# A one-hot row gather on TensorE: 128 contraction lines at once, or two groups of 64

## The chip, the cores and the metric

The kernel runs on all 8 cores of one Trainium2 chip, and every core runs the same program on its own share. The metric is the device time of the slowest core in microseconds (us); smaller is better. The profile shown is that of the slowest core, core 7.

## The reference, cut to what matters

One layer: `x + attention(LN(x)) + ffn(LN(x))` for 8 sequences of 1024 tokens of 256 features. Everything is dense work but one part, a grouped expert product over the tokens that a router picks:

```python
routed_in = xf[flat_idx]                     # 2 experts per token, 8 experts
routed_in = routed_in * weights.reshape(-1, 1)
h = silu(_grouped_mm(routed_in, w1, counts)) * _grouped_mm(routed_in, w3, counts)
routed_out = _grouped_mm(h, w2, counts)
out = shared.at[flat_idx].add(routed_out)
```

`flat_idx` holds expert numbers, 0 to 7. So only rows 0 to 7 of the flattened input are ever gathered, each scaled by a router weight of its own, and only rows 0 to 7 of the output receive a sum. A scaled copy `w * x_r` of row `r` goes to the expert in whose stretch of the sorted list it falls, and with `a = x_r @ w1`, `b = x_r @ w3` the hidden row is `silu(w * a) * (w * b)`.

## The kernel before, in words

Core `i` computes sequence `i` of the dense part, and of the routed part the output row `i`. Every core runs the router over all 8192 tokens. The tokens lie in 64 tiles of 128 (`NTT` = 64), in four chunks of 16 tiles (`CT` = 16, `NCH` = 4).

For its one row a core has `a` for all 8 experts (8 x 128 numbers, `HID` = 128) and, for each token tile, a matrix `ws` of 128 tokens x 32 columns (`SLOT` = 32): column `e` of the first 8 holds the token's weight if its copy goes to expert `e`, and zero otherwise; the next 8 hold what rounding took from these weights, the third 8 the weights again. `a_parts`, transposed, gives the 32 lines that these columns meet: `a` rounded, `a` rounded once more, and the rest of `a`. So `ws @ a` for a token tile picks the right expert's row and scales it, in rounded operands (type `f32r`, one pass per product) that keep the precision. Then `silu`, then `ws.T @ silu(...)` sums over the tokens.

The end of the program, from L1039 on, is this routed part. Its steps by engine:

- VectorE (DVE) `weights(q)`, L774 to L791, makes `ws` of chunk `q` in four operations (L779, L784, L786, L790).
- TensorE (PE) `weight_transposes(q)`, L1044 to L1052, waits for them and turns them, four token tiles per 128x128 transpose: 4 slots x 32 columns become 128 contraction lines. The result, four groups of four tiles, stands in one PSUM bank (`p_wst`).
- ScalarE (ACT), L446, for chunk 0, and `copy_weights(q)` on DVE, L793 to L795, for the others, copy it to SBUF as `ws_t[q]`, rounded.
- PE `gather(n)`, L1054 to L1066: eight token tiles. Two products (`j` = 0, 1) take 128 contraction lines (4 tiles x 32) as weights, and as moving operand `a_blk`, 128 lines x 512 columns, block diagonal: lines of slot `t` hold `a` in the columns of block `t` and zeros elsewhere. So one product gives 128 tokens x (4 tiles x 128). The two products fill the two banks of `z[n % 2]` (banks 6 and 7, or 4 and 5).
- ACT, L451, applies `silu` to both banks at once, 1024 columns, into `s_rows`, for n = 0 to 7.
- PE `reduce(n)`, L1068 to L1078: eight products of 128 tokens x 32 columns by 128 columns, in float32 (each stands as two matrix multiplies in the trace), four at a time in four column groups of the array, summed over all n in `p_acc`.

PE's order of these steps is written out by hand at the end of its program:

```python
weight_transposes(0)
d_part(3, [1])
gather(0)
gather(1)
weight_transposes(1)
for n in range(NTT // 8):
    if n + 2 < NTT // 8:
        gather(n + 2)
    if n in (0, 2):
        weight_transposes(n // 2 + 2)
    reduce(n)
```

DVE's order is written out too: `weights(0)`, `weights(1)`, `copy_weights(1)`, `weights(2)`, `copy_weights(2)`, `weights(3)`, `copy_weights(3)`, then the additions of the dense part's results to `own` (`add_parts` L493 and L496, `add_o` L503, `add_d` L511), and then L819, which copies `p_acc` for the last products of the routed part (L1095, L1024) and the output row (L824). Each engine runs its instructions in the order of its program. `gather(n)` waits for `ws_t` of its chunk `n // 2` and, from n = 2 on, for the `silu` of n - 2; `reduce(n)` waits for the `silu` of n. `keep_clock` products on `ones` (L921) write to an unused place.

Of the kernel before, what the change touches and what calls it, by code (L numbers as in the profile page):

```python
# [4 lines left out]
P = 128  # L5
CORES = 8
DIM = 256
# [3 lines left out]
TILE = 512  # L11
# [6 lines left out]
E, GRP, HID = 8, 4, 128  # L18
QTR = DIM // 4
SLOT = 32  # L20
# [16 lines left out]
ROW_BUFS = 4  # L37
# [10 lines left out]
def build(nc, x_t, x_own, x_row, small, w_up, w_down, w_o, w1, w2, w3, identity, consts, out_own, out_row):  # L48
    f32, f32r, bf16, i32 = mybir.dt.float32, mybir.dt.float32r, mybir.dt.bfloat16, mybir.dt.int32
    ALU = mybir.AluOpType  # L50
    ACT = mybir.ActivationFunctionType
    AX = mybir.AxisListType
    V, G, A, T = nc.vector, nc.gpsimd, nc.scalar, nc.tensor
# [8 lines left out]
    with ctx:  # L62
        def sb(name, shape, dt=f32):
            return ctx.enter_context(nc.sbuf_tensor(name, shape, dt))
# [11 lines left out]
        s_rows = xt[:, 0, 2 * CHUNK:4 * CHUNK].rearrange("p (u n) -> p u n", u=ROW_BUFS)  # L76
# [101 lines left out]
        ws_t = [ws_tr_sb[:, q, :] for q in range(NCH)]  # L178
# [5 lines left out]
        a_h = sb("a_h", [P, E], f32r)  # L184
        a_parts = sb("a_parts", [P, 4, 4, E])
        b_f = sb("b_f", [P, E])
        a_blk = sb("a_blk", [P, 4, HID], f32r)
        acc_sb = sb("acc_sb", [P, HID])

        pairs = [ctx.enter_context(nc.psum_tensor("pair%d" % i, [P, 1024], f32)) for i in range(4)]  # L190
# [10 lines left out]
        p_a, p_y, p_acc = bank[7][:, 0:HID], bank[1][:, 0:QTR], bank[1][:, P:P + HID]  # L201
        p_count = bank[0][:, 0:P]
        p_wst = bank[0]
        z = [pairs[3], pairs[2]]
# [125 lines left out]
        def _(act):  # L330
# [106 lines left out]
            drain_o(2)  # L437
            act.wait_ge(a_tr, 1)
            for t in range(4):
                A.activation(a_blk[SLOT * t:SLOT * t + SLOT, t, :], p_a[SLOT * t:SLOT * t + SLOT, :], ACT.Copy)\  # L440
                    .then_inc(a_ready, 1)

            drain_d(2)
# [383 lines left out]
        def _(pe):  # L827
# [98 lines left out]
            for k in range(KC):  # L926
                last = T.matmul(p_wg, avg[:, :], wg[:, k, :], start=(k == 0), stop=(k == KC - 1))
# [24 lines left out]
            for k in range(KC):  # L952
                last = T.transpose(p_row[:, k * E:k * E + E], row_n[:, k * P:(k + 1) * P], ident[0:E, 0:E])
# [30 lines left out]
            for k in range(KC):  # L984
                for c in range(4):
                    last = T.matmul(p_s[SLOT * c:SLOT * c + SLOT, :], row_x[:, k, :], wup[:, k, c * P:(c + 1) * P],
                                    start=(k == 0), stop=(k == KC - 1))
# [15 lines left out]
            for k in range(KC):  # L1003
                for c in range(4):
                    w = (w1_sb, w3_sb)[c // 2]
                    last = T.matmul(p_ab[SLOT * c:SLOT * c + SLOT, :], row_x[:, k, :],  # L1006
                                    w[:, k, 4 * (c % 2):4 * (c % 2) + 4, :].rearrange("p g h -> p (g h)"),
                                    start=(k == 0), stop=(k == KC - 1))
# [4 lines left out]
            for g in range(4):  # L1013
                last = T.transpose(p_ab_t[:, g * P:(g + 1) * P], ab_sb[:, g * P:(g + 1) * P], ident)
# [7 lines left out]
            def quarters(w, weights, start, stop):  # L1022
                for c in range(4):
                    last = T.matmul(p_y[SLOT * c:SLOT * c + w.shape[1], :], w, weights[:, c * QTR:(c + 1) * QTR],  # L1024
                                    start=start, stop=stop)
                return last
# [5 lines left out]
            for k in range(KC):  # L1032
                last = quarters(row_en[:, k, :], wo[:, k, :], False, k == KC - 1)
# [4 lines left out]
            for q in range(NCH):  # L1038
                last = T.matmul(p_count, ones_b[:, :], picked[:, CT * q:CT * q + CT, :].rearrange("p t e -> p (t e)"),  # L1039
                                start=(q == 0), stop=(q == NCH - 1))  # L1040
# [13 lines left out]
            def gather(n):  # L1054

                q = n // 2
                pe.wait_ge(ws_sb, q + 1)
                if n == 0:
                    pe.wait_ge(a_ready, 4)
                if n >= 2:  # L1060
                    pe.wait_ge(row_act_ready, n - 1)
                for j in range(2):
                    at = (2 * n + j) % 4
                    last = T.matmul(z[n % 2][:, j * TILE:(j + 1) * TILE], ws_t[q][:, at * P:(at + 1) * P],  # L1064
                                    a_blk[:, :, :].rearrange("p t h -> p (t h)"), start=True, stop=True)
                last.then_inc(gathered, 1)  # L1066

            def reduce(n):  # L1068

                pe.wait_ge(row_act_ready, n + 1)  # L1070
                if n == 0:
                    pe.wait_ge(row_added, 1)
                for j in range(8):
                    c = j % 4
                    last = T.matmul(p_acc[SLOT * c:SLOT * c + SLOT, :], ws[:, 8 * n + j, :],  # L1075
                                    s_rows[:, n % ROW_BUFS, j * HID:(j + 1) * HID],
                                    start=(n == 0 and j < 4), stop=(n == NTT // 8 - 1 and j >= 4))
                last.then_inc(reduced, 1)  # L1078

# [11 lines that stand above are left out]
# [8 lines left out]
            for g in range(E):  # L1099
                last = quarters(h_row[:, g:g + 1], w2_sb[:, g, :], g == 0, g == E - 1)  # L1100
# [85 lines left out]
```

## Time and profile before

| what | us |
|---|---|
| time of the kernel before, median of 3 runs | 85.11 (84.68 to 86.1) |
| time of the profiled execution | 84.5 |
| span of that execution on its slowest core, first to last instruction | 82.7 |
| spans of the 8 cores | 81.5 to 82.7 |

The profiled execution took 1.8 us more than its span, for what lies around the first and the last instruction. It is the one from which all durations below come. In the trace a matrix multiply stands with its modelled end, so that products which follow each other closely overlap in the rows; the pace of a series is the distance between two starts. PEld rows are the loads of the stationary operand. A row can join several instructions of one line: it gives the start of the first, the time to the end of the last, and their number after the x. A note in brackets is the idle time of the engine before the row and what ended it; "issue" stands for a wait that no semaphore in the trace explains.

### The profile page before, as it was taken

How to read it: one execution, taken by the hardware profiler on the slowest of the kernel's cores; microseconds unless marked ns; L12 is line 12 of the kernel's file. 1: busy time of each engine (PE TensorE's matmuls, PEld its weight loads, DVE VectorE, ACT ScalarE, POOL GpSimd, SP SyncE). 2: the span in 40 equal slices, each digit the busy share in tenths (PEclk: the TensorE clock that was granted, in tenths of full speed). 3: DMA queues.
4: the chain of work that ended last, by engine and by line, in shares of the span. 5: the costliest groups of instructions: out<-in, count | busy, mean ns of one | idle time of the engine just before them, and what ended most of it. 6: DMA issues, size and time to landing. Idle time of an engine off the chain costs nothing.

```text
span 82.7 us, 1890 instructions; the slowest of 8 cores (81.5 to 82.7 us)
## 1 busy us (share of the span) xinstructions
PE 73.9 (89%) x742; PEld 47.7 (58%) x742; DVE 58.0 (70%) x197; ACT 46.4 (56%) x65; POOL 9.8 (12%) x30
## 2 busy tenths in 40 slices
PE   3999499999979999999999999996995949999880
PEld 3998376553634544535538882784883716656560
DVE  2078993299993689999998999995029286599710
ACT  0335552999923999960856924267200993858000
POOL 6005763000000006100002000024000000000000
PEclk9999999999999999999999999999999999999999
DMA  0899999999999998799998000000000000003730
GB/s 17 213 213 271 340 301 277 333 353 366 359 315 317 349 307 320 183 256 234 285 291 309 8 0 0 0 0 0 8 0 4 0 0 0 0 0 109 279 135 1
DMA packets 4681, 13.96 MB, mean 169 GB/s; under 512 B 568, under 2 KB 832, under 8 KB 4544
## 3 DMA queue, kind: packets, MB, share of 16 engines
q1 hardware_dynamic: 4216, 13.63, 53.2%
q10 hardware_dynamic: 456, 0.21, 1.0%
q8 instruction: 6, 0.10, 0.5%
q14 instruction: 3, 0.02, 0.1%
HBM read 12.79 MB, written 1.05 MB: 167 GB/s over the span
## 4 chain that ended last, share of the span: by engine, by line
PE 59%; DVE 22%; DMA 6%; issue 3%; ACT 3%; POOL 2%; POOLq 0%; SPq 0%; DVEq 0%
PE pair L842 16%; PE pair L899 15%; PE pair L854 10%; DMA own<-x_own 6%; DVE e_sb L483 6%; DVE xt L516 3%; PE pair L1064 3%; PE pair L1050 3%; DVE own L496 2%; PE pair L1006 2%; DVE own L493 2%; PE pair L1024 2%; PE pair L833 2%; PE pair L921 1%; PE pair L1075 1%
## 5 line engine op out<-in xcount | busy, mean ns | idle before, releaser
L842 PE MATMUL pair<-xnt,wup 128*128 128x512 f32 x32 | 16.0, 611 | 0.0
L921 PE MATMUL pair<-ones 128*128 128x128 f32 x54 | 9.0, 327 | 1.3 <-DVE ones_b L700 1.3
L451 ACT ACTIVATE xt<-pair 128x1024 f32<-128x1024 f32 x8 | 8.1, 1025 | 2.6 <-PE pair L1064 2.6
L921 PEld LDWEIGHTS pair<-ones 128*128 128x128 f32 x54 | 8.2, 236 | 1.5 <-DVE ones_b L700 1.3
L842 PEld LDWEIGHTS pair<-xnt,wup 128*128 128x128 f32 x32 | 5.3, 189 | 5.0 <-issue 4.9
L899 PE MATMUL pair<-wdn,xn 128*128 128x256 f32 x32 | 8.1, 391 | 0.0
L899 PE MATMUL pair<-wo,e_sb 128*128 128x256 f32 x32 | 7.7, 382 | 0.0
L350 ACT ACTIVATE sq_b<-xt 128x2048 f32<-128x2048 f32 x4 | 7.4, 1902 | 0.0
L854 PE MATMUL pair<-xt,wgx 128*32 128x256 f32 x112 | 7.4, 382 | 0.0
L899 PEld LDWEIGHTS pair<-wdn,xn 128*128 128x128 f32 x32 | 5.7, 190 | 1.6 <-issue 0.8
L899 PEld LDWEIGHTS pair<-wo,e_sb 128*128 128x128 f32 x32 | 5.9, 190 | 0.9 <-issue 0.2
L1064 PE MATMUL pair<-a_blk,ws_tr_sb 128*128 128x512 f32 x16 | 5.6, 440 | 0.8 <-DVE ws_tr_sb L795 0.8
L350 ACT ACTIVATE sq<-xt 128x2048 f32<-128x2048 f32 x3 | 5.6, 1906 | 0.0
L854 PEld LDWEIGHTS pair<-xt,wgx 128*32 128x32 f32 x112 | 3.3, 109 | 3.4 <-issue 1.5
L1075 PE MATMUL pair<-xt,ws 128*32 128x128 f32 x128 | 4.9, 278 | 0.1
L795 DVE CAST ws_tr_sb<-pair 128x512 fp32r<-128x512 f32 x3 | 2.1, 691 | 3.5 <-PE pair L1050 3.5
L361 ACT ACTIVATE l_sb<-pair 128x512 f32<-128x512 f32 x2 | 1.2, 598 | 5.9 <-PE pair L854 5.9
L1075 PEld LDWEIGHTS pair<-xt,ws 128*32 128x32 f32 x128 | 3.1, 109 | 2.2 <-ACT xt L451 1.1
L854 PE MATMUL pair<-sq_b,wsq 128*32 128x256 f32 x64 | 4.2, 380 | 0.0
L413 ACT ACTIVATE xt<-pair 128x512 f32<-128x512 f32 x3 | 1.8, 598 | 3.7 <-PE pair L899 3.7
L373 ACT ACTIVATE xn<-own,shift,rstd 128x256 f32<-128x256 f32 x4 | 2.2, 595 | 3.0 <-POOL shift L302 3.0
L1050 PE MATMUL pair<-ident,ws 128*128 128x128 f32 x16 | 2.5, 279 | 1.4 <-DVE ws L790 1.4
(178 smaller groups left out, 128.5 us busy)
## 6 DMA issues: line engine op xcount, KB each, us to landing
xt<-x_t SPq DMA_DIRECT2D x7, 1024.0 KB, 17.4
xt<-w SPq DMA_DIRECT2D x4, 512.0 KB, 7.0
own<-x_own SPq DMA_DIRECT2D x4, 256.0 KB, 5.5
sq<-w SPq DMA_DIRECT2D x1, 1024.0 KB, 11.4
out_own<-own SPq DMA_DIRECT2D x4, 256.0 KB
wup<-w_up SPq DMA_DIRECT2D x1, 512.0 KB, 7.7
wdn<-w_down SPq DMA_DIRECT2D x1, 256.0 KB, 20.8
wo<-w_o SPq DMA_DIRECT2D x1, 256.0 KB, 17.7
```

Source lines behind the costliest of these rows:

```text
L350: A.activation(sq_of[a][:, :, h * HALF:h * HALF + HALF], xt[:, :, HALF * j:HALF * j + HALF], ACT.Square).then_inc(sq_ready, 1)
L373: A.activation(xn[:, t, :], own[:, t, :], ACT.Identity, bias=shift[:, t:t + 1], scale=rstd[:, t:t + 1]).then_inc(xn_ready[i], 1)
L451: A.activation(s_rows[:, n % ROW_BUFS, :], z[n % 2][:, :], ACT.Silu).then_inc(row_act_ready, 1)
L483: V.tensor_tensor_scan(e_sb[:, k, TILE * i:TILE * i + TILE], lam[:, k:k + 1].to_broadcast([P, TILE]), xnt[:, i, k, :], start, ALU.mult, AL ...
L516: V.scalar_tensor_tensor(e_sq[:, k, :], e_sb[:, k, :], c_sq[:, k:k + 1], e_sb[:, k, :], ALU.mult, ALU.mult).then_inc(esq_ready, 1)
L842: last = T.matmul(up[i][2 * m + n], wup[:, k, cols], xnt[:, i, k, :], start=(k == 0), stop=(k == KC - 1))
L854: last = T.matmul(to[:, halves, :], w[:, SLOT * slot:SLOT * slot + SLOT], groups[:, c, halves, :], start=(start and j == 0), stop=(stop an ...
L899: last = T.matmul(bank_of[:, t * DIM:(t + 1) * DIM], rows_of(t, k), w[:, k, :], start=(k == 0), stop=(k == KC - 1))
L921: T.matmul(bank[6][:, 0:P], ones[:, :], ones[:, :], start=True, stop=True)
L1050: last = T.transpose(p_wst[:, j * P:(j + 1) * P], ws[:, t:t + 4, :].rearrange("p t r -> p (t r)"), ident)
L1064: last = T.matmul(z[n % 2][:, j * TILE:(j + 1) * TILE], ws_t[q][:, at * P:(at + 1) * P], a_blk[:, :, :].rearrange("p t h -> p (t h)"), sta ...
L1075: last = T.matmul(p_acc[SLOT * c:SLOT * c + SLOT, :], ws[:, 8 * n + j, :], s_rows[:, n % ROW_BUFS, j * HID:(j + 1) * HID], start=(n == 0 a ...
```

## The change

Each product of the gather is cut in two by its contraction lines. Slots 0 and 1 (lines 0 to 63) and slots 2 and 3 (lines 64 to 127) each have a product of their own, with 256 moving columns in place of 512. `a_blk` is two blocks wide: slots `t` and `t + 2` share the columns of block `t % 2`, in other lines. The product of lines 0 to 63 writes the first bank of `z[n % 2]`, that of lines 64 to 127 the second, and they are issued in turn: `j` = 0 for both groups, then `j` = 1. The blocks of 128 columns stand in another order in `z` and `s_rows`, and `reduce` picks them accordingly.

```diff
-        a_blk = sb("a_blk", [P, 4, HID], f32r)
+        a_blk = sb("a_blk", [P, 2, HID], f32r)
...
-                A.activation(a_blk[SLOT * t:SLOT * t + SLOT, t, :], p_a[SLOT * t:SLOT * t + SLOT, :], ACT.Copy)\
+                A.activation(a_blk[SLOT * t:SLOT * t + SLOT, t % 2, :], p_a[SLOT * t:SLOT * t + SLOT, :], ACT.Copy)\
                     .then_inc(a_ready, 1)
...
                 for j in range(2):
                     at = (2 * n + j) % 4
-                    last = T.matmul(z[n % 2][:, j * TILE:(j + 1) * TILE], ws_t[q][:, at * P:(at + 1) * P],
-                                    a_blk[:, :, :].rearrange("p t h -> p (t h)"), start=True, stop=True)
+                    for u in range(2):
+                        rows_u = slice(2 * SLOT * u, 2 * SLOT * u + 2 * SLOT)
+                        last = T.matmul(z[n % 2][:, u * TILE + j * DIM:u * TILE + (j + 1) * DIM],
+                                        ws_t[q][rows_u, at * P:(at + 1) * P],
+                                        a_blk[rows_u, :, :].rearrange("p t h -> p (t h)"), start=True, stop=True)
                 last.then_inc(gathered, 1)
...
                 for j in range(8):
                     c = j % 4
+                    at = 4 * (j % 4 // 2) + 2 * (j // 4) + j % 2
                     last = T.matmul(p_acc[SLOT * c:SLOT * c + SLOT, :], ws[:, 8 * n + j, :],
-                                    s_rows[:, n % ROW_BUFS, j * HID:(j + 1) * HID],
+                                    s_rows[:, n % ROW_BUFS, at * HID:(at + 1) * HID],
```

The order of the steps stays; ACT, DVE and the DMA queue have the same instructions in the same order, and POOL's early clearing of `a_blk` has half the columns. On PE the first place that matters is the first two gathers, between the last dense product (L899) and the transposes of chunk 1 (L1050). `pair` are the PSUM tiles (pair 3 and pair 2 are the two `z`); lines with - are those before, with + those now; L1066 is now the line of the gather's products.

```order
 L899 MATMUL pair1<-wdn,xn 128x256 x2
-L1064 MATMUL pair3<-a_blk,ws_tr_sb 128x512 x2
-L1064 MATMUL pair2<-a_blk,ws_tr_sb 128x512 x2
+L1066 MATMUL pair3<-a_blk,ws_tr_sb 128x256 x4
+L1066 MATMUL pair2<-a_blk,ws_tr_sb 128x256 x4
 L1050 MATMUL pair0<-ident,ws 128x128 x4
```

Four products of 512 columns have become eight of 256, between the same neighbours.

The second place is on PE too: the gathers of n = 3 and n = 4, around the reduce of n = 1, ahead of the transposes of chunk 3. L1079 is now the line of the reduce.

```order
-L1075 MATMUL pair0<-xt,ws 32x128 x8
-L1064 MATMUL pair2<-a_blk,ws_tr_sb 128x512 x2
-L1075 MATMUL pair0<-xt,ws 32x128 x8
-L1064 MATMUL pair3<-a_blk,ws_tr_sb 128x512 x2
+L1079 MATMUL pair0<-xt,ws 32x128 x8
+L1066 MATMUL pair2<-a_blk,ws_tr_sb 128x256 x4
+L1079 MATMUL pair0<-xt,ws 32x128 x8
+L1066 MATMUL pair3<-a_blk,ws_tr_sb 128x256 x4
 L1050 MATMUL pair0<-ident,ws 128x128 x4
```

Nothing has moved past anything: each gather has four products in place of two.

## Rows read from the trace of the kernel before

**Rows 1.** The page: busy us (share of the span) and instructions; PE's granted clock

```profile
PE 73.9 (89%) x742; PEld 47.7 (58%) x742; DVE 58.0 (70%) x197; ACT 46.4 (56%) x65; POOL 9.8 (12%) x30
...
PEclk9999999999999999999999999999999999999999
```

**Rows 2.** The chain that ended last, in order of time: start us, us, what

```profile
69.54 0.65 PE pair L1064 x2
...
78.04 0.21 DVE acc_sb L819
```

**Rows 3.** Timeline, from the last dense product to the second copy: columns as described above

```profile
63.85 1.03 PE L899 MATMUL pair<-wdn,xn 128*128 128x256 f32 x4
64.70 0.77 PEld L1064 LDWEIGHTS pair<-a_blk,ws_tr_sb 128*128 128x128 f32 x4 [0.22 <-ACT ws_tr_sb L446]
64.70 1.20 PE L1064 MATMUL pair<-a_blk,ws_tr_sb 128*128 128x512 f32 x4
65.74 0.60 PE L1050 MATMUL pair<-ident,ws 128*128 128x128 f32 x4
66.37 0.69 DVE L795 CAST ws_tr_sb<-pair 128x512 fp32r<-128x512 f32 x1 [1.75 <-PE pair L1050]
```

**Rows 4.** Timeline of two narrow windows inside the first two gathers, PE alone

```profile
65.04 0.63 PE L1064 MATMUL pair<-a_blk,ws_tr_sb 128*128 128x512 f32 x2
...
65.27 0.62 PE L1064 MATMUL pair<-a_blk,ws_tr_sb 128*128 128x512 f32 x2
```

**Rows 5.** Timeline from chunk 2's transposes to chunk 3's copy

```profile
68.31 0.42 PEld L1050 LDWEIGHTS pair<-ident,ws 128*128 128x128 f32 x4 [0.89 <-DVE ws L790]
68.89 0.38 PEld L1075 LDWEIGHTS pair<-xt,ws 128*32 128x32 f32 x16 [0.17 <-issue]
68.90 0.64 PE L1075 MATMUL pair<-xt,ws 128*32 128x128 f32 x16
69.00 0.69 DVE L795 CAST ws_tr_sb<-pair 128x512 fp32r<-128x512 f32 x1 [0.75 <-PE pair L1050]
69.47 0.30 PEld L1064 LDWEIGHTS pair<-a_blk,ws_tr_sb 128*128 128x128 f32 x2 [0.20 <-issue]
70.12 0.38 PEld L1075 LDWEIGHTS pair<-xt,ws 128*32 128x32 f32 x16 [0.35 <-issue]
70.23 1.03 ACT L451 ACTIVATE xt<-pair 128x1024 f32<-128x1024 f32 x1 [1.32 <-PE pair L1064]
70.59 0.28 DVE L790 TENSOR_TENSOR ws<-hot,row_wl 128x128 f32<-128x128 f32 x1
70.69 0.30 PEld L1064 LDWEIGHTS pair<-a_blk,ws_tr_sb 128*128 128x128 f32 x2 [0.20 <-issue]
71.91 0.69 DVE L795 CAST ws_tr_sb<-pair 128x512 fp32r<-128x512 f32 x1 [1.03 <-PE pair L1050]
```

**Rows 6.** Timeline of the end, from chunk 3's copy to the copy of the sum

```profile
72.52 1.22 DVE L493 TENSOR_TENSOR own<-own,xt 128x1024 f32<-128x1024 f32 x1
...
75.63 1.03 ACT L451 ACTIVATE xt<-pair 128x1024 f32<-128x1024 f32 x1 [0.21 <-PE pair L1064]
...
77.28 0.71 PE L921 MATMUL pair<-ones 128*128 128x128 f32 x4
...
77.96 0.28 DVE L819 COPY acc_sb<-pair 128x128 f32<-128x128 f32 x1
```

**Rows 7.** Timeline around the only product of 64 lines

```profile
46.31 0.27 PE L995 MATMUL pair<-ident,row_h 64*128 64x64 f32 x1
46.51 0.51 PEld L899 LDWEIGHTS pair<-wdn,xn 128*128 128x128 f32 x3
```

**Rows 8.** Groups from 60 us on, shapes apart: busy us, mean ns, idle before

```profile
L1075 PE MATMUL pair<-xt,ws 128*32 128x128 f32 x128 | 4.9, 278 | 0.1
...
L1064 PEld LDWEIGHTS pair<-a_blk,ws_tr_sb 128*128 128x128 f32 x16 | 2.5, 188 | 2.3 <-DVE ws_tr_sb L795 1.0 <-issue 1.0 <-ACT ws_tr_sb L446 0.2
L899 PE MATMUL pair<-wdn,xn 128*128 128x256 f32 x8 | 2.1, 386 | 0.0
```

## The prediction

> **What bounds the kernel now.** I read the page first: PE is busy 89% of the span and its granted clock is at the full level, 2.4 GHz, in every slice [rows 1]. That says little about the gather, which lies in the last fifth of the program. So I took the chain that ended last. The gather's products stand on it several times, one gather at 0.65 us [rows 2], but its later part is DVE's, up to the copy of the sum at 78.04. Then the timeline of that part.
>
> Its beginning: the first two gathers, from 64.70, are four products back to back; the transposes of chunk 1 follow at 65.74 and DVE's copy of them at 66.37 [rows 3]. That copy starts DVE's series: weights of chunk 2, which the transposes at 68.31 wait for, copy at 69.00, weights of chunk 3 until 70.59 + 0.28 = 70.87, copy of chunk 3 at 71.91 after 1.03 us of waiting for PE [rows 5]. From there DVE works without a wait, through the additions to `own` (no row of it has an idle note), until it copies the sum at 77.96 [rows 6]. PE's last reduce was over by then: a clock product starts at 77.28. So what sets the end is when DVE gets chunk 3's transposes. A gather on PE counts as far as it stands ahead of the copy at 66.37 or of the one at 71.91: those of n = 0, 1, 3 and 4. That of n = 2 lies in PE's wait for DVE before 68.31, those of n = 5, 6 and 7 come after.
>
> **What a gather costs now.** Products of 512 columns follow each other at 65.27 - 65.04 = 0.23 us [rows 4]. The first takes 65.04 - 64.70 = 0.34, for its weights must first be loaded [rows 3, 4], 0.11 more. One load shows 0.188 [rows 8] and two in a row 0.30 [rows 5], so loads follow each other at 0.11. A whole gather between two reduces, load to load, is 70.12 - 69.47 = 0.65, and a reduce 69.47 - 68.89 = 0.58 (the next one 70.69 - 70.12 = 0.57) [rows 5].
>
> When PE goes from products of 128 x 128 to those in column groups or back, it stops. The first reduce runs from 68.90 to 69.54 and one of its passes shows 0.278, so the last starts at 69.26; the next load comes at 69.47 [rows 5, 8]. Its 16 passes of 128 columns go in four rounds, one every (0.64 - 0.278) / 3 = 0.12, so the last has streamed after 0.12, and the stop is 0.21 - 0.12 = 0.09. Between gathers and transposes, both 128 x 128, there is none: the last product starts at 65.50, 0.23 after the one at 65.27, and is over when the transposes start at 65.74 [rows 3, 4]. Does a product of 64 lines stop the engine too? One row shows it: the transpose of 64 lines starts at 46.31, streams 64 columns, half of the 0.12, and the next load is at 46.51 [rows 7]; it stops for 0.14 or so. I take 0.09 at each change, since the row with full columns is nearer.
>
> The Trainium skill says the same (TensorEngine Tiling (Array Packing), Key Properties): a change of the tiling mode, not of the tile alone, drains TensorE. The trace agrees, with 0.09. This rule speaks against the change, since the gathers next to transposes had no such stop; by it the sum is -0.50, and without the stops it would be -0.74, the last rival.
>
> **The change part by part.** It takes 16 products of 512 columns and adds 32 of 256, with 32 loads in place of 16. I take a pass of 256 columns at half of 0.23, 0.115, and the two groups as running side by side: a pair takes 0.115. No row shows two row groups at work; the nearest is the reduce, whose 16 passes of 128 columns in four column groups take 0.64, where four transposes of 128 columns, one after the other, take 0.60: they overlap [rows 3, 5]. The bounds: 0.115 a pair if they overlap in full, 0.23 if not at all, which is also what two loads one after the other take (2 x 0.11). I take the lower end, by the reduce row.
>
> A gather between two reduces is then 0.10 (load) + 2 x 0.115 + 0.09 (stop) = 0.42 for 0.65. Four gathers lie on the path:
>
> - n = 0 and 1. The last dense pass starts at 64.88 - 0.386 = 64.50 [rows 3, 8]; four of them pace at (1.03 - 0.386) / 3 = 0.215. With a stop the first load comes at 64.50 + 0.215 + 0.09 = 64.81, 0.11 later than now. Then 0.10 + 4 x 0.115 + 0.09, so the transposes load at 65.46. From a load after a stop to DVE's copy it is 69.00 - 68.31 = 0.69 [rows 5]: copy at 66.15, for 66.37. Gain 0.22.
> - n = 2: no gain; PE waits for DVE. Everything up to 68.31 moves by 0.22, since DVE's work between the copies is unchanged.
> - n = 3: 68.31 and 68.89 become 68.09 and 68.67; gather at 69.25, reduce at 69.67 (gain 0.45 by now).
> - n = 4: gather at 70.24, done with its stop at 70.66. Chunk 3's weights end on DVE at 70.87 - 0.22 = 70.65, and the transposes load 0.05 after them, at 70.70: DVE ends last, by 0.04. Copy at 70.70 + 0.69 = 71.39 to 71.41, for 71.91. Gain 0.50.
>
> From there DVE carries it: the copy of the sum at 77.46. Is the sum there? `silu` takes 1.03 [rows 5] and is fed by gathers every 0.42 + 0.58 = 1.00, so ACT becomes the pace-maker: the `silu` of n = 3 starts at 69.25 + 0.10 + 0.23 + 0.20 = 69.78 (0.20 from the end of the products at 70.03 to ACT at 70.23 now), n = 4 at 70.80, n = 5 at 72.42 after transposes and reduce, n = 6 at 73.45 and n = 7 at 74.48, for 75.63 now [rows 6]. It ends at 75.51, and the reduce of n = 7 at about 76.1. So PE is done 1.1 earlier than now, and 1.3 before DVE needs it. Most of what the change saves on PE, 8 x 0.23 = 1.8, is lost in that wait: DVE's additions do not move closer together.
>
> The rest costs nothing. `a_blk` is cleared early on POOL and filled by the same four copies; `reduce` reads other columns with the same eight products; `silu` reads the same two banks. PE is idle for about 0.8 more before the last products, between clock products; the clock held its full level through a wait of 0.89 on DVE [rows 1, 5].
>
> Sum: span 82.7 - 0.5 = 82.2, the profiled execution 84.5 - 0.5 = 84.0. That execution lay 0.6 below the median of 85.11, so against the median I forecast 85.11 - 0.5 = 84.6.
>
> **The rivals.** In all, with p for a pair's time, the copy of chunk 3 moves by 8p - 1.48: four pairs for n = 0 and 1 (4p - 0.68), two for n = 3 (2p - 0.46), two for n = 4 (2p - 0.34), and not below -0.50, where DVE's own work ends last. It turns at p = 0.185.
>
> - One after the other. If the groups do not overlap, or the loads of 128 columns pace them, p is 0.23: nothing is saved on the products, and the stops ahead of and behind the first two gathers and behind n = 4 stay. +0.36, 84.9, against the median 85.5. For it: twice as many loads, each 0.11 alone. Against: the reduce's overlap. The Trainium skill has a rule here too (TensorE: Matmul & The Clock Gate, LDWEIGHTS): loading goes by columns, so that half the lines do not halve it. The same page of the Trainium skill (Part 3) lets loads of other row groups overlap running products. No row here shows either for row groups.
> - The rate falls. If half-height products of 256 columns need two passes at the float32 pace of 0.215 [rows 3], p is 0.43: 8p - 1.48 = +1.96 at the copy, and gathers 5, 6 and 7 cost 0.10 + 0.86 + 0.09 - 0.65 = 0.40 more each, so the reduce ends 77.28 + 1.96 + 1.2 = 80.4, after DVE at 79.9, and the end moves by 80.4 + 0.05 - 77.96 = 2.5. 87.0, against the median 87.6. For it: the trace has no `f32r` product of fewer than 512 columns. Against: nothing else in the type changes.
> - No stop. If 64-line groups mix freely with 128 x 128 products, the transposes of chunk 1 come 4 x 0.115 = 0.46 earlier and DVE's wait of 1.03 shrinks to 0.05 + 0.69: 0.46 + 0.28 = 0.74. 83.8, against the median 84.4. Against: [rows 7].
>
> **How the numbers follow.** Overlap with stops 0.65; one after the other 0.20; no stop 0.08; the rate falls 0.04; 0.03 for what I don't see. All but the rate case and the unseen lie within 2% (1.7 us), about what a measurement of this kernel tells from no change. Slower by more: 0.04 and 0.01 of the unseen, 0.05; faster by more: the other 0.02; within: 0.93. The range takes in -0.74 and +0.36 and what three runs scatter (84.68 to 86.1): 83.9 to 85.6.
>
> **What would show it.** Right: the gather's rows as 32 products of 256 columns in pairs with nearly one start, pairs 0.12 apart; a load to the next reduce's load in 0.42; 0.2 between the last product of a gather and the first load of the transposes; DVE's last copy of transposes at 71.4 with a wait near 0.75; `silu` without idle time for n = 6 and 7; PE idle for longer before L1099. Wrong: starts that alternate at 0.115 or more, or a product that lasts as long as one of 512 columns; or a sum copied when PE, not DVE, is late.

## The result, and the profile after

| | before | after |
|---|---|---|
| median time, us | 84.81 (84.5 to 86.99, 20 runs) | 85.6 (84.7 to 86.33, 20 runs) |
| ratio | 1 | 1.0054, 95% interval 1.0032 to 1.0076 |

The forecast was 84.6 on a base of 85.11, 0.5 us less. The measured change is 0.0054 x 84.81 = 0.46 us more: small, but clear of zero, and the other way. This ratio, like those below, leaves out executions that count as slow (five of 20 before and nine of 20 after, where ten of the 11 kept have a core that lost clock all the same). By the medians of all executions the change is 0.79 us more. What decides it is that some cores run a part of the program at half clock, and the slowest of eight cores makes the time; so the rows below show a core without and a core with such a part. First the spans and mean granted clocks of cores 3 to 7, of the profiled execution of the changed kernel.

```profile
core 3: 81.7 us, clock 1.000
core 4: 81.4 us, clock 1.000
core 5: 83.8 us, clock 0.980
core 6: 83.4 us, clock 0.980
core 7: 82.1 us, clock 1.000
```

Before, the eight cores took 81.5 to 82.7. Now the six cores at full clock take 81.4 to 82.1, and the two others 83.4 and 83.8. Over the 21 executions of the changed kernel whose cores were listed, 66 of 168 core executions had a mean clock below 0.985; those at full clock had a median span of 82.0, those 66 of 83.3. Only one of the 21 had no such core: it took 84.7. In the kernel before, run beside the experiments, it was 4 of 520 core executions, in 4 of 65 executions, which took 86.02 to 86.26. In the 20 executions of the kernel before that stand in the table above the cores were not listed; five of them took 86.06 to 86.99 and the rest at most 85.11, so it may have fallen in five of 20 there, where the changed kernel fell in 20 of 21.

**A core at full clock.** The timeline of core 7 of the changed kernel, the core shown of the kernel before; these rows answer to [rows 3, 5, 6].

```profile
63.76 1.03 PE L899 MATMUL pair<-wdn,xn 128*128 128x256 f32 x4
...
64.72 0.53 PEld L1066 LDWEIGHTS pair<-a_blk,ws_tr_sb 64*128 64x128 f32 x8 [0.33 <-ACT ws_tr_sb L446]
64.72 0.74 PE L1066 MATMUL pair<-a_blk,ws_tr_sb 64*128 64x256 f32 x8
65.38 0.42 PEld L1050 LDWEIGHTS pair<-ident,ws 128*128 128x128 f32 x4
...
66.08 0.69 DVE L795 CAST ws_tr_sb<-pair 128x512 fp32r<-128x512 f32 x1 [1.55 <-PE pair L1050]
...
67.03 0.50 PE L1066 MATMUL pair<-a_blk,ws_tr_sb 64*128 64x256 f32 x4 [0.99 <-ACT xt L451]
...
68.01 0.42 PEld L1050 LDWEIGHTS pair<-ident,ws 128*128 128x128 f32 x4 [0.68 <-DVE ws L790]
68.02 0.66 PE L1050 MATMUL pair<-ident,ws 128*128 128x128 f32 x4 [0.48 <-DVE ws L790]
68.60 0.38 PEld L1079 LDWEIGHTS pair<-xt,ws 128*32 128x32 f32 x16 [0.17 <-issue]
...
69.17 0.30 PEld L1066 LDWEIGHTS pair<-a_blk,ws_tr_sb 64*128 64x128 f32 x4 [0.20 <-issue]
...
69.60 0.38 PEld L1079 LDWEIGHTS pair<-xt,ws 128*32 128x32 f32 x16
...
70.64 0.43 PEld L1050 LDWEIGHTS pair<-ident,ws 128*128 128x128 f32 x4 [0.17 <-DVE ws L790]
...
71.34 0.69 DVE L795 CAST ws_tr_sb<-pair 128x512 fp32r<-128x512 f32 x1 [0.75 <-PE pair L1050]
...
72.35 3.04 ACT L451 ACTIVATE xt<-pair 128x1024 f32<-128x1024 f32 x3 [0.60 <-PE pair L1066]
...
76.01 0.71 PE L921 MATMUL pair<-ones 128*128 128x128 f32 x4
...
77.39 0.28 DVE L819 COPY acc_sb<-pair 128x128 f32<-128x128 f32 x1
```

Read against the rows of before, step by step. Eight products of the first two gathers take 0.74 and the next load comes 65.38 - 64.72 = 0.66 after the first. The first two products together take 0.38, so the four pairs follow each other at (0.74 - 0.38) / 3 = 0.12; the last two, none shorter than 0.27, fill 0.27 together from 65.18, so they start nearly at once: the groups run side by side. A gather between two reduces takes 69.60 - 69.17 = 0.43, for 0.65. From the last dense products to the first DVE copy it is 66.08 - 63.76 = 2.32, for 66.37 - 63.85 = 2.52 [rows 3]; from that copy to the one of chunk 3 it is 71.34 - 66.08 = 5.26, for 71.91 - 66.37 = 5.54 [rows 3, 5], and DVE's wait ahead of it 0.75, for 1.03. Together 0.48 less. `silu` of the last three gathers runs without a break, 3.04 in one row. From there on DVE sets the pace, 77.39 - 71.34 = 6.05 to the copy of the sum as before, and PE, done with its reduces at 76.01, waits for it.

**A core that fell.** Windows on core 5 of the changed kernel: busy time of each engine (instructions), then PE's granted clock.

```profile
64.88:68.20 3.32, 1.85 (x18) 1.30 (x17) 1.81 (x5) 3.31 (x4) 0.00 (x0) 1.00 0.00 0
68.25:71.60 3.35, 3.35 (x39) 2.32 (x40) 1.81 (x5) 1.18 (x2) 0.00 (x0) 0.50 0.00 0
71.70:75.00 3.30, 3.30 (x61) 2.20 (x57) 1.94 (x3) 2.44 (x4) 0.00 (x0) 1.00 0.02 5
```

And its timeline around the fall:

```profile
67.20 0.50 PE L1066 MATMUL pair<-a_blk,ws_tr_sb 64*128 64x256 f32 x4 [0.99 <-ACT xt L451]
...
68.17 1.10 PE L1050 MATMUL pair<-ident,ws 128*128 128x128 f32 x4 [0.47 <-DVE ws L790]
...
69.21 1.08 PE L1079 MATMUL pair<-xt,ws 128*32 128x128 f32 x16
```

From the first gather to the transposes of chunk 2, PE waits for others 0.99 and 0.47 and works in short pieces between; then the clock stands at 0.50, that is 1.2 GHz in place of 2.4, for some 3.4 us. The transposes take 1.10 there, for 0.66, and the reduce 1.08, for 0.64. This core ends 83.8 - 82.0 = 1.8 us after the median, over all executions, of the cores at full clock. With two cores in five falling, hardly an execution is without one.

The same two waits in the kernel before, on core 7:

```profile
67.13 0.72 PE L1064 MATMUL pair<-a_blk,ws_tr_sb 128*128 128x512 f32 x2 [0.79 <-DVE ws_tr_sb L795]
68.31 0.66 PE L1050 MATMUL pair<-ident,ws 128*128 128x128 f32 x4 [0.46 <-DVE ws L790]
```

And a window of core 0, at full clock in both, of the kernel before:

```profile
65.00:68.50 3.50, 2.26 (x13) 1.40 (x12) 1.81 (x5) 3.49 (x4) 0.00 (x0) 1.00 0.00 0
```

and of the changed kernel:

```profile
65.00:68.50 3.50, 2.03 (x24) 1.34 (x24) 1.87 (x6) 3.44 (x4) 0.00 (x0) 1.00 0.00 0
```

PE is busy 0.23 us less there, and one of its waits is 0.2 longer. By itself this does not decide a fall: core 7 of the changed kernel has the waits of core 5, 0.99 and 0.48, and is as busy from 64.88 to 68.20, 1.85 of 3.32, and its clock held. What picks the cores that fall is open.

### The profile page after: what moved, and what is told of

It reads as the page before. It is cut to its first block, busy times and chain, and to the rows that moved or that the text cites. A ratio compares the mean times of both kernels' runs of the same rounds, so it can differ in the third digit from the quotient of the medians.

```text
span 83.8 us, 1922 instructions; the slowest of 8 cores (81.4 to 83.8 us)
## 1 busy us (share of the span) xinstructions
PE 74.6 (89%) x758; PEld 49.1 (59%) x758; DVE 58.1 (69%) x197; ACT 46.3 (55%) x65; POOL 9.6 (11%) x30
## 4 chain that ended last, share of the span: by engine, by line
PE 60%; DVE 24%; DMA 5%; issue 3%; ACT 2%; POOL 2%; POOLq 0%; DVEq 0%
PE pair L842 15%; PE pair L899 14%; PE pair L854 10%; DVE e_sb L483 6%; DMA par<-small 5%; PE pair L1050 4%; DVE xt L516 3%; DVE own L496 2%; PE pair L1079 2%; PE pair L1006 2%; PE pair L1066 2%; DVE own L493 2%; PE pair L1024 2%; PE pair L833 2%; DVE stats L468 2%
## 5 line engine op out<-in xcount | busy, mean ns | idle before, releaser
L921 PE MATMUL pair<-ones 128*128 128x128 f32 x54 | 9.8, 349 | 1.3 <-DVE ones_b L700 1.3
L921 PEld LDWEIGHTS pair<-ones 128*128 128x128 f32 x54 | 9.0, 258 | 1.5 <-DVE ones_b L700 1.3
L899 PE MATMUL pair<-wdn,xn 128*128 128x256 f32 x32 | 8.1, 391 | 0.0
L899 PE MATMUL pair<-wo,e_sb 128*128 128x256 f32 x32 | 7.7, 382 | 0.0
L899 PEld LDWEIGHTS pair<-wdn,xn 128*128 128x128 f32 x32 | 5.7, 190 | 1.6 <-issue 0.8
L899 PEld LDWEIGHTS pair<-wo,e_sb 128*128 128x128 f32 x32 | 5.9, 190 | 0.9 <-issue 0.2
L1079 PE MATMUL pair<-xt,ws 128*32 128x128 f32 x128 | 5.7, 309 | 0.1
L1066 PE MATMUL pair<-a_blk,ws_tr_sb 64*128 64x256 f32 x32 | 4.0, 342 | 1.0 <-ACT xt L451 1.0
L1079 PEld LDWEIGHTS pair<-xt,ws 128*32 128x32 f32 x128 | 3.5, 121 | 1.6 <-ACT xt L451 0.7
L1050 PE MATMUL pair<-ident,ws 128*128 128x128 f32 x16 | 3.1, 323 | 1.5 <-DVE ws L790 1.5
L1066 PEld LDWEIGHTS pair<-a_blk,ws_tr_sb 64*128 64x128 f32 x32 | 2.5, 200 | 2.8 <-DVE ws_tr_sb L795 1.6
```

Source lines behind the costliest of these rows:

```text
L899: last = T.matmul(bank_of[:, t * DIM:(t + 1) * DIM], rows_of(t, k), w[:, k, :], start=(k == 0), stop=(k == KC - 1))
L921: T.matmul(bank[6][:, 0:P], ones[:, :], ones[:, :], start=True, stop=True)
L1050: last = T.transpose(p_wst[:, j * P:(j + 1) * P], ws[:, t:t + 4, :].rearrange("p t r -> p (t r)"), ident)
L1066: last = T.matmul(z[n % 2][:, u * TILE + j * DIM:u * TILE + (j + 1) * DIM], ws_t[q][rows_u, at * P:(at + 1) * P], a_blk[rows_u, :, :].rear ...
```

## The experiments

"Fallen" are core executions with a mean clock below 0.985; "full" is the median span of cores at full clock. The ratio is against the kernel before, run on the same chip beside each.

| run | fallen | full, us | ratio (95%) |
|---|---|---|---|
| the changed kernel | 66 of 168 | 82.0 | 1.0054 (1.0032 to 1.0076) |
| fill_after | 0 of 48 | 81.8 | 0.9942 (0.9923 to 0.9961) |
| fill_two | 0 of 48 | 81.8 | 0.9938 (0.9921 to 0.9956) |
| fill_u_outer | 0 of 48 | 81.8 | 0.994 (0.9925 to 0.9955) |
| half_columns | 16 of 96 | 81.55 | 0.9977 (0.9948 to 1.0006) |
| half_longer | 36 of 88 | 81.8 | 1.0052 (1.002 to 1.0084) |
| fill_before | 0 of 96 | 82.3 | 1.0005 (0.9991 to 1.0019) |
| longer_wait | 1 of 96 | 82.5 | 1.0026 (1.0009 to 1.0043) |
| wait_more | 35 of 48 | 83.6 | 1.0318 (1.0263 to 1.0373) |
| order_before | 1 of 96 | 82.5 | 1.0027 (1.0014 to 1.0039) |
| fill_order | 3 of 48 | 81.0 | 0.9865 (0.9832 to 0.9898) |
| fill_order_2 | 1 of 56 | 81.4 | 0.993 (0.9902 to 0.9958) |
| order_2_before | 0 of 64 | 83.0 | 1.0094 (1.0063 to 1.0124) |

The kernel before had a full median of 82.3 beside each of the twelve experiments; beside the changed kernel its cores were not listed. The changed kernel itself was not run again beside the experiments, so shares of fallen cores from different rows can also differ by when they were measured. In two executions, 93.16 us in fill_order and 92.76 in half_longer, two cores each stand at a mean clock of 0.84 to 0.86, far lower than the 0.96 to 0.98 of the others; they count as fallen, and what happened there is open.

### Does the change do what it should where the clock holds?

**fill_after**: products on `ones`, which nobody reads, where PE waits.

```diff
+            def fill(n):
+                for _ in range(n):
+                    T.matmul(bank[1][:, 2 * P:3 * P], ones[:, :], ones[:, :], start=True, stop=True)
...
             weight_transposes(1)
+            pe.wait_ge(row_added, 1)
+            fill(4)
             for n in range(NTT // 8):
                 if n + 2 < NTT // 8:
                     gather(n + 2)
+                if n == 0:
+                    fill(2)
```

> The changed kernel with six products on ones added where PE waits for DVE: four behind the transposes of chunk 1, two behind the gather of n = 2, into an unused part of a PSUM bank. Theory (PE now waits longer between 65 and 68 us, and on some cores the granted clock then falls to 1.2 GHz for 3.4 us): every core keeps a clock of 1.000, the sum of the prediction shows, 0.4 to 0.5 us below the kernel before, ratio 0.994 to 0.996. Rival (the products in two row groups lower the clock by themselves, waits or not): as many cores at 0.98 as in the changed kernel, ratio 1.003 to 1.008.

Measured: no core fell, 84.03 us, ratio 0.9942, that is 0.49 us less than before: the forecast's 0.50. PE's timeline on core 7 (L1070 is the gather, L1046 the filling products, L1054 the transposes):

```profile
64.72 0.73 PE L1070 MATMUL pair<-a_blk,ws_tr_sb 64*128 64x256 f32 x8
65.38 0.66 PE L1054 MATMUL pair<-ident,ws 128*128 128x128 f32 x4
65.88 1.06 PE L1046 MATMUL pair<-ones 128*128 128x128 f32 x8
67.04 0.51 PE L1070 MATMUL pair<-a_blk,ws_tr_sb 64*128 64x256 f32 x4
67.47 0.71 PE L1046 MATMUL pair<-ones 128*128 128x128 f32 x4
68.02 0.65 PE L1054 MATMUL pair<-ident,ws 128*128 128x128 f32 x4
```

The gather and the transposes start where they start on core 7 of the changed kernel, 64.72 and 68.02; the added products stand in the waits and delay nothing. They do no useful work, and yet they take the 0.46 us of loss away and give the 0.49 of gain. Cores did fall on that chip at that time: in half_columns, below, run beside fill_after, it was 16 of 96.

**fill_two**: `fill(2)` behind the transposes of chunk 1 alone.

> The changed kernel with two of the six products on ones alone, behind the transposes of chunk 1: 0.44 us of PE work, about what the change had taken out of the first three gathers, so that PE waits about as long as in the kernel before, with the row groups at work. Theory: at most 5 in 100 cores below 0.985, ratio 0.993 to 0.997. Rival (row groups by themselves): a third or more of the cores at 0.98, ratio 1.003 to 1.008.

Measured: 0 of 48 fallen, ratio 0.9938. Two products, 0.44 us of PE time, are enough, with the row groups at work as in the changed kernel.

**fill_before**: the same six products in the kernel before.

> The kernel before with the same six products on ones at the same places. Theory: they stand where PE waits and delay nothing, so cores at full clock keep their span within 0.1 us, and cores at 0.98 become rarer than in the kernel before; ratio 0.997 to 1.002. Rival (the falls have nothing to do with PE's waits): as many cores at 0.98 as before.

Measured: ratio 1.0005, full cores unchanged, 0 of 96 fallen for 1 of 184 in the kernel before beside it. That the products cost nothing is shown; with so few falls before, that they make them rarer is not.

### Is it the row groups, or how little PE does?

**half_columns**: the kernel before, with 128 lines, where each product takes 256 of its 512 columns; half of the gather's work is left out.

```diff
-                    last = T.matmul(z[n % 2][:, j * TILE:(j + 1) * TILE], ws_t[q][:, at * P:(at + 1) * P],
-                                    a_blk[:, :, :].rearrange("p t h -> p (t h)"), start=True, stop=True)
+                    last = T.matmul(z[n % 2][:, j * TILE:j * TILE + DIM], ws_t[q][:, at * P:(at + 1) * P],
+                                    a_blk[:, 0:2, :].rearrange("p t h -> p (t h)"), start=True, stop=True)
```

> The kernel before, all 128 lines per product, but each product of the gather takes 256 of its 512 columns, so half of the gather's work is left out (what silu reads in the other half is old data). PE is as little busy in that stretch as in the changed kernel, with no row groups and no stops. Theory (waiting lowers the clock): cores at 0.98 in most executions, cores at full clock 0.6 to 0.8 us shorter than before, the slowest core about 0.5 to 1 us longer, ratio 1.002 to 1.012. Rival (row groups lower the clock): all cores at 1.000, ratio 0.990 to 0.993.

Measured: 16 of 96 fallen, so cores fall with no row group in the program, and full cores are 0.75 shorter, as expected. The ratio, 0.9977, is below the expected range: the share of fallen cores was less than half of the changed kernel's, so the row groups were not out of the question yet.

**longer_wait**: the kernel before, and one more DVE operation ahead of the weights of chunk 2.

```diff
             copy_weights(1)
+            V.tensor_copy(idle[:, :], ones[:, 0:1].to_broadcast([P, DIM]))
             weights(2)
```

> The kernel before, products of 128 lines and all, with one more DVE operation (a copy of 128 x 256 to a place that nobody reads, about 0.4 us) between the copy of chunk 1 and the weights of chunk 2, so that PE waits longer ahead of 68 us. Theory (PE's waiting lowers the clock): cores at full clock 0.3 to 0.4 us longer than in the kernel before, and a good part of the cores, 15 to 50 in 100, at 0.98 and another 1.0 to 1.5 us longer, so that most executions have one; ratio 1.012 to 1.022. Rival (the two row groups lower the clock): cores at 0.98 as rare as in the kernel before (1 of 184), ratio 1.003 to 1.006.

Measured: 1 of 96 fallen, ratio 1.0026. The theory in the form in which it stood, that any more waiting brings the falls, is gone: the operation put the transposes only 0.2 us later, and that did nothing to the clock. By its falls this run agrees with the rival. So the two sides needed a stronger dose, and a run in which only the length of the stretch separates half the columns from the changed kernel.

**wait_more**: six such operations in place of one, `idle` with six places.

> The kernel before with six of the extra DVE copies in place of one: each moved the transposes of chunk 2 by 0.2 us, so PE waits 1.2 us longer ahead of them, with the same products as before and no row groups. Theory, corrected (what counts is how little PE does over the stretch from the first gather to the transposes of chunk 2, be it through a longer wait or through less work, and one copy was too little): cores at full clock at 83.3 to 83.7, and 15 to 60 in 100 of the cores below 0.985; ratio 1.02 to 1.04. Rival (only shorter products or row groups bring the falls, waiting does not): at most 3 in 100 cores below 0.985, ratio 1.012 to 1.017.

Measured: 35 of 48 fallen, more than the range; ratio 1.0318. PE's timeline on core 2 of it, the slowest:

```profile
66.99 0.73 PE L1067 MATMUL pair<-a_blk,ws_tr_sb 128*128 128x512 f32 x2 [0.79 <-DVE ws_tr_sb L796]
69.38 0.33 PE L1053 MATMUL pair<-ident,ws 128*128 128x128 f32 x1 [1.66 <-DVE ws L791]
```

All eight cores of this execution stood at 0.980. There are no row groups here and all products are those of before; PE only waits 1.66 in place of 0.46. Waiting alone, if it is long enough, brings the falls.

**half_longer**: half the columns and one extra DVE operation, 0.2 us.

> Half of the gather's work left out as in the run with half the columns, and one extra DVE copy, so that the stretch is about as long as in the changed kernel (0.2 us longer than with half the columns alone), with as many columns streamed. Theory: the share of fallen cores rises from 16 of 96 to that of the changed kernel, 30 to 50 in 100; ratio 1.002 to 1.010. Rival (products of 64 lines count for less than their time, and this makes the rest of the difference): the share stays between 12 and 25 in 100, ratio 0.999 to 1.003.

Measured: 36 of 88 fallen, 41 in 100 where the changed kernel has 39, ratio 1.0052 for 1.0054. PE's timeline on core 5:

```profile
64.50 0.74 PE L1067 MATMUL pair<-a_blk,ws_tr_sb 128*128 128x256 f32 x4
...
66.93 0.47 PE L1067 MATMUL pair<-a_blk,ws_tr_sb 128*128 128x256 f32 x2 [1.25 <-ACT xt L452]
67.86 0.66 PE L1053 MATMUL pair<-ident,ws 128*128 128x128 f32 x4 [0.45 <-DVE ws L791]
```

From the first gather to the transposes of chunk 2 it is 67.86 - 64.50 = 3.36, for 68.02 - 64.72 = 3.30 in the changed kernel, with as many columns streamed; without the extra operation it was 0.2 less. Between these two runs with half the columns the share of fallen cores rises with this length, to that of the changed kernel at its length. So nothing here asks for an effect of the row groups themselves; that they have a small one is not excluded. Nor does PE's busy time in this stretch order the runs by itself: it is 1.65 of 3.15 us in half_columns on core 7, with 16 of 96 fallen, and 1.83 of 3.30 in the changed kernel, with 66 of 168. How little PE may do is open.

### Does the order of the products matter?

**fill_u_outer**: fill_after with `for u` outside and `for j` inside, so that both products of one group are issued first.

> The changed kernel with the six filling products, and the four products of a gather in the other order: both of lines 0 to 63, then both of lines 64 to 127. Theory (products of different groups run side by side, those of one group follow each other at 0.115): only the middle two of a gather still overlap, each gather costs 0.115 more, and the copy of chunk 3 comes 0.2 to 0.35 later than with the products in turn; ratio 0.996 to 0.999. Rival (the order does not matter, all four loads are pulled ahead): ratio 0.993 to 0.996 as with the products in turn.

Measured: 0.994, as with the products in turn; the rival was right. The first gathers of core 7 of this run:

```profile
64.87 0.74 PE L1070 MATMUL pair<-a_blk,ws_tr_sb 64*128 64x256 f32 x8
```

0.74 for eight products, as with the order of the change. So it isn't the order of issue that pairs the products; how PE comes to pair them is not shown by the row.

### DVE's order at the end

**order_before**: in the kernel before, DVE's end in another order.

```diff
-            add_o(3)
-            add_d(3)
             dve.wait_ge(reduced, NTT // 8)
             V.tensor_copy(acc_sb[:, :], p_acc).then_inc(acc_ready, 1)
+            add_o(3, [0])
             dve.wait_ge(h_sum, 1)
             V.tensor_tensor(h_row, p_h, b_f[:, :], ALU.mult).then_inc(h_row_ready, 1)
+            add_o(3, [1])
+            add_d(3)
```

> The kernel before with the other order of DVE's last operations alone (copy of the sum and product with b ahead of two of the last three additions). In the kernel before PE's last reduce is over 0.6 us before DVE copies the sum. Theory: it gains those 0.5 to 0.7 us and no more, ratio 0.991 to 0.995; with the 0.9865 of the kernel with row groups, filling products and this order, the row groups are then worth 0.4 to 0.8 us more where DVE does not hold them back. Rival (the end is set by something behind that copy): ratio 0.998 to 1.002.

Measured: 1.0027. Windows of the trace, DVE's busy time, PE's clock, then the share and the rate of the DMA, of the slowest core of the kernel before, core 7:

```profile
79.00:80.00 1.00, 0.00 (x0) 1.00 0.60 227
80.00:81.00 1.00, 0.22 (x1) 1.00 0.08 16
```

and of order_before, core 1:

```profile
79.00:80.00 1.00, 0.51 (x2) 1.00 0.08 16
80.00:81.00 1.00, 0.00 (x0) 1.00 0.67 248
```

The last quarter of `own` is stored 1 us later, since its addition comes later, and what the output row gained the store lost. So in the kernel before, two ends lie close together: pulling one ahead at the cost of the other gains nothing.

**fill_order**: fill_after and this order. Here PE's sum is ready earlier, and the additions come earlier too.

> The changed kernel with the six products, and on DVE the copy of the sum and the product with b moved ahead of the last additions to own (two of three of them after). Theory (DVE's additions kept back what PE had gained; PE's last reduce is over 1.3 us before DVE copies the sum): the copy of the sum comes 1.4 to 1.7 us earlier than in the kernel before, the time falls by 1.1 to 1.6 us, ratio 0.981 to 0.987. Rival (something else than DVE's order sets the end, as the last transfer of own): not below the kernel with the products alone, ratio 0.994 to 0.996.

Measured: 0.9865, at the edge of the range of the ratio; 1.14 us less by the ratio, inside the forecast of the time, and 84.48 - 83.68 = 0.80 less by the medians, outside it. It is the fastest version tried, below both kernels. DVE's end in it (L817 is the copy of the sum, L825 the output row):

```profile
76.33 0.29 DVE L817 COPY acc_sb<-pair 128x128 f32<-128x128 f32 x1 [0.26 <-PE pair L1084]
...
77.76 0.69 DVE L512 TENSOR_TENSOR own<-own,pair 128x512 f32<-128x512 f32 x1
78.75 0.22 DVE L825 TENSOR_TENSOR row_y<-row_y,pair 128x64 f32<-128x64 f32 x1 [0.30 <-PE pair L1025]
```

DVE now waits 0.26 for PE's reduce, and the copy comes at 76.33, for 77.39 in the changed kernel. That is gain which the DVE additions had kept back. Three cores fell in this run, two of them in the execution of 93.16 us.

**fill_order_2** and **order_2_before**: a third order (`add_o(3, [0])`, copy of the sum, `add_o(3, [1])`, product with b, `add_d(3)`), with and without the rest.

> The changed kernel with the six products and a third order on DVE: first addition of the attention part, copy of the sum, second such addition, product with b, last addition. In the order tried before, DVE's last addition ended 0.3 us before the output row, and the last transfer of own sets the end about 3.5 us behind it. Theory: that addition now ends 0.3 to 0.5 us earlier and the output row stays where it was, so ratio 0.979 to 0.985. Rival (the output row's transfer was as late): ratio 0.985 to 0.988.

> The kernel before with this third order on DVE alone. Theory: DVE's last addition ends about 0.7 us later than in the kernel before and the output row 0.7 us earlier; the transfer of own, 3.5 us behind that addition, sets the end, 0.3 to 0.5 us earlier than before: ratio 0.993 to 0.997, so that the change is worth 0.9 to 1.3 us with the order and the filling products around it. Rival (as with the second order): ratio 1.000 to 1.003.

Measured: 0.993 and 1.0094; both expectations missed, and on the slow side. In fill_order_2 the last addition does end earlier (76.89 + 0.68 = 77.57 on its core 7), and the kernel is slower than fill_order all the same. The picture of a store that ends a fixed time behind that addition is wrong; what sets the end with this order is open.

## Why the prediction was wrong

- **The pace of the pairs held.** 0.115 forecast, 0.12 in the row of eight products; a gather 0.43 for 0.42. The rival "one after the other" is out, as is "the rate falls".
- **The stops held.** Behind a gather the transposes now load after a stop, 0.66 after the first load where four pairs and a load alone take 0.10 + 4 x 0.12; the Trainium skill's rule (TensorEngine Tiling (Array Packing), Key Properties), that a change of tiling mode drains TensorE, agrees. The load of a 64-line product shows no saving over one of 128 lines, 0.185 on core 7 for 0.188 [rows 8]; the Trainium skill (TensorE: Matmul & The Clock Gate, LDWEIGHTS) says so, and the trace agrees. Eight of these loads end in 0.53, so they overlap.
- **The path held.** Chunk 1's copy 0.20 earlier for 0.22, chunk 3's 0.48 for 0.50, DVE's wait 0.75, the copy of the sum by DVE, PE idle ahead of it: as worked out, on cores at full clock. With the clock held by fill_after the whole kernel gains 0.49.
- **The step that failed** is the one that costed the emptied time at nothing: "n = 2: no gain; PE waits for DVE", and "The rest costs nothing", with the clock covered by "held its full level through a wait of 0.89". The change takes about 0.23 us of products out of each gather. Where a gather stands ahead of a wait for DVE, nothing is gained, but PE is left with less to do between 64.7 and 68.0; the prediction looked at the idle time ahead of the last products alone, where cores 5 and 6 show no fall, and took the full clock of the kernel before as if it belonged to the chip. It belonged to the kernel's load: 4 of 520 core executions fell in it and 66 of 168 in the changed one, and with a longer wait the kernel before fell itself, in 35 of 48 (wait_more). The 0.89 itself was misread: it is the idle time of the load row, and PE's own wait there was 0.46. And a wait's length is no proof of safety: the changed kernel falls after waits of 0.99 and 0.47, and the first of them is for the `silu` of n = 0, which the prediction did not have there.
- **What the runs put in its place.** Fallen cores come with less work (half_columns), with more waiting (wait_more), with both (half_longer, in the share of the change), and go when PE is given useless work (fill_two). The first wording, that any longer wait does it, fell with longer_wait. That the falls need the row groups fell with half_columns and wait_more, and half_longer asks for no part of theirs.
- **The time follows.** A fallen core loses 1.3 us by the medians, 83.3 for 82.0, and the slowest of eight cores counts. Before, that was mostly one at full clock, 82.7 by the median of the 65 executions beside the experiments; now it is a fallen one, 83.8 by the median of the 21: 1.1 more. The medians of the times beside the experiments and of the changed kernel say the same, 84.5 and 85.6; in the first table the kernel before took 84.81, hence 0.79 there. No rival of the prediction had this; the slower rival came near its number for another reason.
- **What PE saved waited for DVE**, as forecast: on core 7 PE was done at 76.01, 1.27 earlier than before (1.1 forecast), and the copy of the sum came 1.38 after that (1.3 forecast). How much time was lost there only fill_order shows: 0.9942 to 0.9865, 0.65 us, a part of the 1.8 that PE saved and not most of it.

## What to carry to other kernels

Time taken out of an engine that then waits is not free on TensorE: ask, for each stretch that gets emptier, whether its granted clock was full because the work kept it so, and read the clock of every core after the change, since one core in eight at half clock for a few microseconds undoes a gain on all of them. Here a few products on constants in the waits held the clock, and cost nothing, since they ended before the wait did. Price a change on the cores at full clock and on the others apart: one median hides that both a gain and a loss are there.

## What the runs showed of the hardware

- The granted clock fell to 0.50 and stayed there for some 3.4 us although no wait of PE in the stretch before was over 1 us (0.99 and 0.47 on core 5). It isn't decided alike on all cores: in the same execution two of eight fell, and in the next others. The Trainium skill tells of a kernel whose clock swung because TensorE had many short waits between groups of products (TensorE: Matmul & The Clock Gate, A second HAM failure mode); the changed kernel agrees, with these two short waits ahead of its fall, and 0 of 48 fell where two useless products were added in such a wait. A single longer wait did it too: 35 of 48 fell where one was 1.2 us longer.
- Two products of 64 lines in `f32r`, in two row groups and two banks, run side by side, pairs at 0.12 on core 7, and it made no difference whether they are issued in turn or group by group (0.994 both times).
